# Deformable convolution: indirect gathers of 128 rows in place of 112

## The diff under test

The two buffers of indices get 128 partitions in place of 112. GpSimd fills both once, at its start, with the number of a valid cell, the table's entry of pixel (0, 0); the copies of indices write partitions 0 to 111 only. Every gather then takes 128 indices and writes all 128 partitions of its slot. The entries on partitions 112 to 127 are read by nobody. The slots had 128 partitions already.

```diff
-        idx_a = sb("idx_a", [TP, NT, K], U32)
-        idx_b = sb("idx_b", [TP, NT, K], U32)
+        idx_a = sb("idx_a", [P, NT, K], U32)
+        idx_b = sb("idx_b", [P, NT, K], U32)
...
+        idx_padded = sem("idx_padded")
...
-                    nc.gpsimd.tensor_copy(buf[:].rearrange("p t k -> p (t k)"),
+                    nc.gpsimd.tensor_copy(buf[0:TP].rearrange("p t k -> p (t k)"),
...
                     pool.indirect_dma_start(
-                        slots[:, n % SLOTS, :, :].rearrange("p s c -> p (s c)"), None,
+                        slots_all[:, n % SLOTS, :, :].rearrange("p s c -> p (s c)"), None,
                         tables[bp].rearrange("e s c -> e (s c)"),
                         bass.IndirectOffsetOnAxis(ap=buf[:, t, k:k + 1], axis=0),
                     ).then_inc(gathered[n % SLOTS], 16)
...
+            for buf in (idx_a, idx_b):
+                nc.gpsimd.memset(buf[:].rearrange("p t k -> p (t k)"), (ABOVE + 1) * TS + 1).then_inc(idx_padded, 1)
+            pool.wait_ge(idx_padded, 2)
```

## The computation

```python
return corner(y0, x0, (1 - wy) * (1 - wx)) + corner(y0, x0 + 1, (1 - wy) * wx) \
     + corner(y0 + 1, x0, wy * (1 - wx)) + corner(y0 + 1, x0 + 1, wy * wx)
...
sampled = _deform_sample(x, ys, xs) * msk[:, None]
out = jnp.einsum('bckhw,ock->bohw', sampled, weight.reshape(O, C, K))
...
x = x + _L0_conv_ref(_gn(x), ...)
x = x + _L1_conv_ref(_gn(x), ...)
```

## The kernel as it stood

| | before |
|---|---|
| time, median of 3 | 4754.65 us |
| the profiled execution, its span | 4762.7 us |
| TensorE matmul busy | 3896.4 us (82%), 16808 instructions |
| VectorE busy | 3269.4 us (69%) |
| ScalarE busy | 2116.5 us (44%) |
| GpSimd busy | 2400.3 us (50%) |
| DMA moved | 1263.68 MB, mean 265 GB/s |
| gathers issued | 1120 (idx_a) and 896 (idx_b), 448 KB each by the pixels' rows |
| gather, issue to landing | 4.8 / 10.2 / 17.1 us (least, median, most) |

### Profiler output for the unedited kernel

One profiled execution on the slowest core, in us unless ns is written; L12 is line 12 of the kernel. 1 busy time (PEld: TensorE's weight loads), 2 busy tenths in 40 slices (PEclk: granted clock), 3 DMA queues, 4 the chain that ended last, 5 costly groups with the idle time before them and its releaser, 6 DMA issues.

```text
span 4762.7 us, 75600 instructions
## 1 busy us (share of the span) xinstructions
PE 3896.4 (82%) x16808; PEld 2632.7 (55%) x16808; DVE 3269.4 (69%) x8391; ACT 2116.5 (44%) x4523; POOL 2400.3 (50%) x2132
## 2 busy tenths in 40 slices
PE   4879898989898987888888898998889888777720
PEld 3746565656565665655565565665666555434410
DVE  3257787867776876677677777776777777777642
ACT  2344555444444454444454454544454544444322
POOL 0045555656555655565646555465656565555300
PEclk9889999989898998999999998998999898888865
DMA  5399999999999998999999998999999999999779
GB/s 150 93 260 293 304 313 279 296 269 264 261 283 257 288 271 244 274 262 265 259 263 290 258 290 255 296 263 269 259 268 288 273 264 260 252 263 273 215 268 360
DMA packets 452606, 1263.68 MB, mean 265 GB/s; under 512 B 44184, under 2 KB 190440, under 8 KB 452184
## 3 DMA queue, kind: packets, MB, share of 16 engines
q0 software_dynamic: 258048, 924.97, 71.6%
q1 hardware_dynamic: 194264, 335.91, 22.2%
HBM read 1064.67 MB, written 196.03 MB: 265 GB/s over the span
## 4 chain that ended last, share of the span: by engine, by line
DMA 37%; PE 24%; issue 19%; DVE 12%; ACT 4%; POOL 2%; SPq 1%; DVEq 1%; POOLq 0%; ACTq 0%
DMA slots<-table,idx_a 15%; DMA slots<-table,idx_b 13%; PE bank L1223 9%; PE bank L1151 9%; DVE comb L716 8%; DMA table<-rows_t 5%; POOL slots L499 2%; PE bank L1209 2%; DMA result<-x1img 2%; PE bank L1128 2%; ACT comb L930 1%; DMA result<-w_def 1%; PE bank L1275 1%; DVE ybuf L819 1%; PE bank L1186 1%
## 5 line engine op out<-in xcount | busy, mean ns | idle before, releaser
L716 DVE SCALAR_TENSOR_TENSOR comb<-slots,wts,comb 112x256 f32<-112x256 f32 x6048 | 2472.9, 479 | 934.6 <-ACT comb L930 799.7
L499 POOL DMA_INDIRECT slots<-table,idx_a x1120 | 1206.7, 1077 | 1389.1 <-DVE comb L716 907.9
L1223 PE MATMUL bank<-samp,w_def 128*128 128x448 f32 x4032 | 1775.7, 588 | 62.1 <-ACT samp L989 62.0
L930 ACT ACTIVATE comb<-slots,wts 112x256 f32<-112x256 f32 x2016 | 988.1, 509 | 1744.2 <-DMA slots<-table,idx_b 996.1
L499 POOL DMA_INDIRECT slots<-table,idx_b x896 | 1159.8, 1294 | 586.6 <-DVE comb L716 374.4
L1223 PEld LDWEIGHTS bank<-samp,w_def 128*128 128x128 f32 x4032 | 806.0, 210 | 753.0 <-issue 661.3
L1209 PE MATMUL bank<-ident,comb 112*128 112x112 f32 x4032 | 611.3, 286 | 429.5 <-ACT samp L989 275.8
L1209 PEld LDWEIGHTS bank<-ident,comb 112*128 112x128 f32 x4032 | 473.0, 151 | 623.5 <-issue 352.8
L1151 PE MATMUL bank<-win_h,w_zh 128*128 128x480 f32 x1568 | 664.4, 424 | 2.4 <-DVE win_l L643 2.4
L1151 PE MATMUL bank<-win_h,w_zl 128*128 128x480 f32 x1568 | 599.4, 382 | 0.0
L1151 PE MATMUL bank<-win_l,w_zh 128*128 128x480 f32 x1568 | 597.2, 381 | 0.0
(11 more groups left out here) (101 smaller groups left out, 1716.8 us busy)
## 6 DMA issues: line engine op xcount, KB each, us to landing
table<-rows_t SPq DMA_DIRECT2D x256, 448.0 KB
raw<-in_xp SPq DMA_DIRECT2D x65, 448.0 KB
ahead<-in_x SPq DMA_DIRECT2D x56, 448.0 KB, 14.3
xres<-in_x SPq DMA_DIRECT2D x56, 448.0 KB, 11.7
x_d<-x1img SPq DMA_DIRECT2D x56, 448.0 KB
y_d<-ybuf SPq DMA_DIRECT2D x112, 224.0 KB, 8.0
slots<-y_d SPq DMA_DIRECT2D x32, 784.0 KB, 7.4
slots<-table,idx_a POOLq DMA_INDIRECT x1120, 10.7
```

Source lines behind the costliest of these rows:

```text
L499: pool.indirect_dma_start(slots[:, n % SLOTS, :, :].rearrange("p s c -> p (s c)"), None, tables[bp].rearrange("e s c -> e (s c)"), bass.In ...
L716: nc.vector.scalar_tensor_tensor(comb[:, n % SBUFS, :], slots[:, n % SLOTS, corner, :], wts[:, corner - 1, t, k:k + 1], comb[:, n % SBUFS, ...
L930: nc.scalar.mul(comb[:, n % SBUFS, :], slots[:, n % SLOTS, 0, :], wts0[:, t, k:k + 1])\
L1223: ins = nc.tensor.matmul(out_ps[m][:, 0:GP], w_def[:, c, k, m * P:(m + 1) * P], samp[:, k % 2, c, :], start=(k == 0 and c == 0), stop=(k = ...
```

## On the chip

Change in run time: -3.6%.

The changed kernel took 4555.95 us, the median of 4 runs (4536.83 to 4561.43), against 4742.52 us for the kernel before (4 runs). The ratio worked out from the single runs is 0.9637 with a 95% interval of 0.9543 to 0.9731 (the two medians alone give 0.961): faster, by 187 us. The profiled execution has a span of 4535.0 us.

A forecast was written before the change was run, and what follows sets the result against it. The prediction took the DMA engines to bound the stage with gathers, and TensorE after the change. It subtracted 220 us of recovered TensorE idle time from 4755 us, giving about 4535 us, range 4380 to 5130 us.

The forecast's parts named there:

- The DMA engines bound the stage with gathers: Stage with gathers: DMA engines are the bound, busy at 0.99 and 1.03 of two stretches, moving only 258 and 264 GB/s.
- The cost of a row more an engine: Gather queue: 8 rows an engine in place of 7, at the old 17.0 GB/s an engine, would add up to 487 us.
- The rate taken from the last stage: Gathers of 128 rows reach the last stage's 23.6 GB/s an engine: 1.39 us each, 2800 us in all, 610 us fewer.
- The DMA total would fall to 3860 us: DMA queues: their total falls from about 4470 us to 3860 us, under TensorE's 3896.4 us, making TensorE the bound.
- 220 us to be had: Stage with gathers: TensorE idles 10 to 27% of the stretches; 5% of 4230 us counted as recovered, some 220 us.
- The other side: Gathers: scattered reads, not shape, make them slow, and the common cell crowds HBM; about 5170 us; slower by over 2% 0.30.

## Review

### Why the prediction was right

**The main cause.** With all 128 partitions filled, the rows of the gathers became quicker than the further rows cost. A row of 4 KB held a DMA engine for 240 ns in the mean with 112 rows and for 179 ns with 128 (median 244 and 159), so that a gather holds each engine for 1.44 us in place of 1.69 although it moves 8 rows an engine in place of 7. That the place of writing alone can do this is shown by gathers of 64 rows of the same cells: with partitions 0 to 63 or 64 to 127 as the target the median row took 247 and 242 ns, with 32 to 95 it took 159, and the kernel took 4439.4 us at 64 to 127 and 4318.9 at 32 to 95, on one chip. Number, bytes and cells of the rows are the same in these runs, so none of them makes the difference.

How the place of writing comes to slow a row is not shown: the records give each row's start, length and size, and not the engine that moved it. Two figures go with the slow rows. Before the change the median row took 169 ns with 8 or fewer gather rows under way and 249 ns with 13 or more, against 159 ns in both cases after it. And of the 64 rows at 0 to 63, 31% took 300 to 400 ns, about twice the floor, against 4% at 32 to 95. The first suggests that rows hold one another up where the place is a bad one, but with 64 rows at 0 to 63 the number under way made little difference (232 and 252 ns), so this stays a guess. Gathers of 112 rows were not tried at other partitions, so a cost of having 7 rows an engine, beside that of the place, isn't excluded.

**The DMA engines bound the stage with gathers.** Right. These engines were 0.98 busy over its 4230 us, at 272 GB/s. After it they were 0.90 busy over 4000 us, at 321 GB/s, and the gathers' share of the chain that ended last fell from 28% to 11%.

**The cost of a row more an engine, 487 us, if rows stayed as slow.** It never came due, since the price of a row fell by a quarter.

**The rate taken from the last stage, 23.6 GB/s an engine, and 2800 us for all gathers.** Right in kind and nearly in size: 22.7 GB/s and 2907 us. The step was an analogy and in part luck. No run shows that the last stage has its rate from its 128 partitions, and its transfers differ in more than these: another queue, rows of 6272 bytes, no scatter, and about a third of them (14 of 44 issued from 4650 to 4740 us) write to HBM. What each of these is worth wasn't measured; together they leave 0.9 GB/s.

**The DMA total would fall to 3860 us, under TensorE's 3896, so that TensorE would be the bound, with 220 us to be had.** The gain was 187 us by the medians (230 us in the profiled stage), so the size was good and the reason only half right. The two queues' total fell from 4467 to 3927 us and stayed above TensorE's, which itself fell to 3825 us. With gathers of 16 rows, whose DMA work is nearly gone (12.3% of the span in place of 64.1%), the kernel took 4264.5 us: gathers still cost the changed kernel 291 us. ScalarE still waits 1284 us for gathers to land (927.6 and 356.9), where it waited 1618 us before. The 220 us were a share picked by feel, not a sum of rows, and that the forecast of 4535 us lies 21 us from the measured 4556 is partly luck. The 220 us were to come from idle time of TensorE; of the stage's 230 us, 153 did. The other 77 us came from shorter matmul time, for which the prediction had no term: the granted clock in the stage was 0.94 where it had been 0.92, at nearly the same number of matmuls (15688 and 15700).

**The other side, that scattered reads make the rows slow and a common cell crowds HBM, with 5170 us.** Both parts fell. Scattered rows run at the 159 ns floor in nine of ten cases after the change, and with 16 different cells in place of the common one the kernel took 4555.2 us against 4556.0. (The 5170 us lie above 5130 us, where the stated range ends; the range didn't cover the other side's own figure.)

### What to carry to other kernels

When a profile shows DMA engines that are full and move far less than other stages of the same kernel do (here 258 GB/s at a share of 0.99, against 363 GB/s at 0.96), look at the duration of single packets of one size, and at which partitions the transfers fill. A gather that fills 128 partitions, some with rows that nobody reads, can be cheaper than one of 112 (here 1.44 us of each engine against 1.69), as long as the further bytes (14% here) cost less than the slower rows do (34% on the mean row here). Which cells the further rows read made no difference here (4555.2 us against 4556.0). Where only 64 partitions are needed, 32 to 95 is the place for them on this evidence (the median row took 159 ns there), not 0 to 63 (247 ns).

### What was not expected

A row in a gather of 64 (partitions 0 to 63) held its engine longer, 266 ns, than in a gather of 112, 240 ns, though the queue was less busy (48.8% against 71.6%): taking bytes away did not make the rest quicker.

GpSimd became busier with no need of its own. The page's rows for issuing a gather, before and then after:

```profile
L499 POOL DMA_INDIRECT slots<-table,idx_a x1120 | 1206.7, 1077 | 1389.1 <-DVE comb L716 907.9
...
L499 POOL DMA_INDIRECT slots<-table,idx_b x896 | 1159.8, 1294 | 586.6 <-DVE comb L716 374.4
```

```profile
L500 POOL DMA_INDIRECT slots<-table,idx_a x1120 | 1343.7, 1200 | 925.2 <-DVE comb L720 462.9
...
L500 POOL DMA_INDIRECT slots<-table,idx_b x896 | 1369.0, 1528 | 486.5 <-DVE comb L720 247.3
```

Its busy time rose from 2400 to 2746 us, and its wait for slots fell from 1282 to 710 us. Most single issues hardly grew (the median is 927 ns before and 941 after in the first group, 927 and 998 in the second); the means grow by some long ones. With gathers of 16 rows the second group still has a mean of 1535 ns at a median of 883, so the number of rows isn't what makes the long ones. Their cause stays open; spans on GpSimd are rough.
